# Two weight slots in the expert loop: VectorE copies the next chunk over, ScalarE clears the down product

## The edit

`gu` becomes two slots of four chunks. Slot 1 takes the shared weights during V', and later the next expert's chunks; VectorE copies each chunk from slot 1 into slot 0 before the next tile uses it, or, where the expert stays the same, from slot 0 onto itself. The indices of the gathers now name the next expert: chunks 0 and 1 move in an expert's first tile, chunk 2 in its third and chunk 3 in its fourth, or in its last where it has fewer. Slot 0 covers x^T, which is stored to HBM and read back ahead of the scores. V' is made column by column, with W' in the `lu` buffers. The down weights are gathered in fp32 from the input, without staging, and the down product runs over two halves of its contraction. hb is written with its columns interleaved to fit. ScalarE copies the down product out of PSUM in place of VectorE. In the front, the layer norm's loads and stores move to ScalarE's queue, the cast of w_out and the reloads of A are issued some blocks later, and the router's constants after block 1.

```diff
+        gu = at("gu", 0, [128, 2 * SLOT], BF16)
+        part_of = lambda k, c: gu[:, k * SLOT + c * 8192:k * SLOT + (c + 1) * 8192]
...
-                R = rgb[n] if b < 16 else xT[n] if b < 32 else rga[n] if b < 48 else wT[n]
+                q, (u, n) = b // 4, group(b)
+                L = lu[q % 3] if b < 48 else xT[u]
+                R = rgb[n] if b < 16 else xT[n] if b < 32 else rga[n] if b < 48 else lu[(0, 1, 2, 1)[n]]
...
+                base = SLOT if i < TS else 0
...
+                            c = 2 * part + k // 8
                             if i == 0:
-                                te.wait_ge(s_ld[2 * part + k // 8], 16)
-                            elif i >= TS:
-                                te.wait_ge(s_ld[2 * part + k // 8], 16 * (i - TS + 2))
+                                te.wait_ge(s_gs[c], 16)
+                            elif i == TS:
+                                te.wait_ge(s_g0[c], 16)
+                            elif i > TS:
+                                te.wait_ge(s_cp, 4 * (i - TS - 1) + c + 1)
                         for n in range(2):
-                            o = part * 16384 + k * 1024 + n * 512
+                            o = base + part * 16384 + k * 1024 + n * 512
...
-                for c in range(4):
-                    if c % 2 == 0:
-                        if i == 0:
-                            te.wait_ge(s_ldd[c // 2], 16)
-                        elif i >= TS:
-                            te.wait_ge(s_ldd[c // 2], 16 * (i - TS + 2))
+                for h in range(2):
                     if i == 0:
-                        free(63, c)
-                    else:
-                        te.wait_ge(s_yev, 4 * (i - 1) + c + 1)
-                    for k in range(8):
-                        o = (c // 2) * 8192 + k * 1024 + (c % 2) * 512
-                        last = te.matmul(bank(psB, c), hT[i % 2][:, k * 128:(k + 1) * 128], dn[:, o:o + 512],
-                                         start=(k == 0), stop=(k == 7))
-                    last.then_inc(s_dmm, 1)
+                        te.wait_ge(s_ldd[h], 16)
+                    elif i >= TS:
+                        te.wait_ge(s_ldd[h], 16 * (i - TS + 2))
+                    for c in range(4):
+                        if h == 0:
+                            if i == 0:
+                                free(63, c)
+                            else:
+                                te.wait_ge(s_yev, 4 * (i - 1) + c + 1)
+                        for k in range(4 * h, 4 * h + 4):
+                            o = k * D + c * 512
+                            last = te.matmul(bank(psB, c), hT[i % 2][:, k * 128:(k + 1) * 128], dn[:, o:o + 512],
+                                             start=(k == 0), stop=(k == 7))
+                        if h == 1:
+                            last.then_inc(s_dmm, 1)
+                        elif c == 3:
+                            last.then_inc(s_dh, 1)
...
                 for kt in range(4):
+                    if i == 0:
+                        te.wait_ge(s_xr[kt], 16)
...
+                    ve.tensor_scalar(fc[k][:, :], it[:, :], 2.0 + k, None, op0=ALU.is_lt)
+                    ve.tensor_scalar(fd[k][:, :], it[:, :], 2.0 + k, None, op0=ALU.is_equal)
...
+                for k in range(2):
+                    ve.tensor_mul(fc[k][:, :], fc[k][:, :], lst[:, :])
...
+                for k in range(2):
+                    ve.tensor_add(fc[k][:, :], fc[k][:, :], fd[k][:, :])
...
+                    ve.scalar_tensor_tensor(gidx[:, c * NS:(c + 1) * NS], (eq, eq, fc[0], fc[1])[c][:, :], -OFF,
+                                            rw[c % 2][:, :], op0=ALU.mult, op1=ALU.add)
...
-                ve.tensor_mul(hb[i % 2][:, n * 512:(n + 1) * 512], sil[:, n * 512:(n + 1) * 512],
-                              bank(psA, 2 + n)).then_inc(s_h, 1)
-
-            def y_evac(i):
-                for c in range(4):
-                    ve.wait_ge(s_dmm, 4 * i + c + 1)
-                    if c % 2 == 0 and i > 0:
-                        ve.wait_ge(s_y[c // 2], 16 * i)
-                    ve.tensor_copy(yb[c // 2][:, (c % 2) * 512:(c % 2 + 1) * 512], bank(psB, c)).then_inc(s_yev, 1)
-
+                ve.tensor_tensor(hb[i % 2][:, :].rearrange("t (j p) -> t p j", p=128)[:, 64 * n:64 * n + 64, :],
+                                 sil[:, n * 512:(n + 1) * 512].rearrange("t (p j) -> t p j", j=8),
+                                 bank(psA, 2 + n).rearrange("t (p j) -> t p j", j=8), op=ALU.mult).then_inc(s_h, 1)
...
+            def next_chunk(i, c, at_slot):
+
+                done = (s_gh, s_gmm, s_uh, s_umm)[c]
+                ve.wait_ge(done, i if c % 2 == 0 else 2 * i)
+                ve.wait_ge(s_ld[c], 16 * (i - TS))
+                ve.tensor_copy(part_of(0, c), gu[:, bass.ds(at_slot + c * 8192, 8192)]).then_inc(s_cp, 1)
+
+            words = []
             for i in range(TL + 1):
+                ahead = TS <= i < TL
+                held = []
+                if ahead:
+                    if i == TS:
+                        for w in range(2):
+                            words.append(ve.value_load(slw[0:1, w:w + 1]))
+                    t = i + 1 - TS
+                    first = nc.next_id()
+                    reg = ve.alloc_register(f"slot_of_{i + 1}")
+                    ve.reg_mov(reg, ((words[t // 20] >> (t % 20)) & 1) * SLOT)
+                    at_slot = ve.snap(reg, donate=True, min_val=0, max_val=SLOT)
+                    for c in range(3):
+                        next_chunk(i + 1, c, at_slot)
                 h_mul(i, 0)
                 h_mul(i, 1)
-                if i > 0:
-                    y_evac(i - 1)
+                if ahead:
+                    next_chunk(i + 1, 3, at_slot)
+                    for reg in temporaries(first) + [reg]:
+                        ve.free_register(reg)
...
+                    sc.wait_ge(s_xn, t + 1)
+                    sc.dma_start(out=d_xn[t * 128:(t + 1) * 128, :], in_=xnb[t % 2][:, :]).then_inc(s_xo[t % 2], 16)
+                    if t + 3 < NT:
+                        sc.dma_start(out=xch[t % 3][:, :], in_=i_x[(t + 3) * 128:(t + 4) * 128, :]
+                                     ).then_inc(s_x[t % 3], 16)
+                    sc.wait_ge(s_ht, t + 1)
...
+            def y_half(i, h):
+                for c in (2 * h, 2 * h + 1):
+                    sc.wait_ge(s_dmm, 4 * i + c + 1)
+                    if c % 2 == 0:
+                        if i > 0:
+                            sc.wait_ge(s_y[h], 16 * i)
+                        elif h == 0:
+                            sc.wait_ge(s_evD, dve_evacs(63, 3))
+                    sc.copy(yb[h][:, (c % 2) * 512:(c % 2 + 1) * 512], bank(psB, c)).then_inc(s_yev, 1)
...
-            def stage_piece(e, piece):
-                h = piece
-                gp.dma_start(out=d_wd[e - 1, :, h, :, :].rearrange("p j d -> j p d"),
-                             in_=i_wd[e, :, 1024 * h:1024 * h + 1024].rearrange("(j p) d -> j p d", p=128)
-                             ).then_inc(s_sg[e], 16)
...
-                gp.dma_start(out=dn[:, h * 8192:(h + 1) * 8192].rearrange("p (j d) -> p j d", j=8),
-                             in_=src[:, 1024 * h:1024 * h + 1024].rearrange("(j p) d -> p j d", p=128)
+                gp.dma_start(out=dn[:, h * 8192:(h + 1) * 8192],
+                             in_=src.rearrange("(p j) d -> p (j d)", p=128)[:, h * 8192:(h + 1) * 8192]
...
-                if b in (13, 14, 16, 20):
-                    u = {13: 0, 14: 1, 16: 2, 20: 3}[b]
+                if b in (13, 18, 21, 24):
+                    u = {13: 0, 18: 1, 21: 2, 24: 3}[b]
                     load_a(4 + u, u)
-                if 16 <= b < 20:
-                    r = b - 16
+                if 20 <= b < 24:
+                    r = b - 20
                     gp.dma_start(out=d_wout[512 * r:512 * (r + 1), :],
                                  in_=i_wout[512 * r:512 * (r + 1), :]).then_inc(s_wc[r], 16)
-                if b in (24, 28, 32, 36):
-                    q = 8 + (b - 24) // 4
+                if b in (25, 28, 32, 36):
+                    q = {25: 8, 28: 9, 32: 10, 36: 11}[b]
                     load_q(q, q - 8, 0, 16, s_L[q % 3])
-                if b in STAGE_B:
-                    stage_piece(*pieces[nst])
-                    nst += 1
...
+                if b in (49, 51, 54, 56):
+                    c = {49: 0, 51: 1, 54: 2, 56: 3}[b]
+                    load_gu(1, c, i_swg, i_swu, s_gs[c])
+                if b == 53:
                     load_down(0, i_swd)
-                    load_down(1, i_swd)
-                if b >= 61:
-                    load_gu(b - 61, i_swg, i_swu)
             gp.wait_ge(s_mm, 4 * NBK)
-            load_gu(3, i_swg, i_swu)
+            load_down(1, i_swd)
...
-            def chunk(i, c):
+            def ahead(i, c):
+                t = i - TS
                 if i == TS:
```

(139 more changed lines are left out.)

95 lines of the change are left out of this document (48 added, 47 removed).

## The computation

```python
xn = layernorm(x)                                   # [2048, 2048]
q, k, v = split(xn @ w_qkv.T + b_qkv)               # attention, one head
attn = softmax(q @ k.T / sqrt(2048)) @ v @ w_out.T + b_out
h = rmsnorm(xn) * rms_weight
w = top-2 of softmax(h @ router_w), normalized      # 8 experts
moe = sum_e w[:, e] * ((silu(h @ w_gate[e]) * (h @ w_up[e])) @ w_down[e])
sh = (silu(h @ sw_gate) * (h @ sw_up)) @ sw_down    # shared expert
out = x + attn + moe + sh
```

## The kernel as it stood

| | before |
|---|---|
| time, median of 3 runs | 3219.04 us (3188.11 to 3391.59) |
| span of the profiled execution, slowest core | 3231.2 us |
| spans of the 8 cores | 3125.9 to 3231.2 us |
| PE busy | 2583.8 us (80%) |
| DVE / ACT / POOL busy | 655.1 / 251.3 / 400.7 us |
| DMA, bytes moved | 511.96 MB, mean 158 GB/s |
| chain that ended last | PE 67%, DMA 17%, SPq 10% |

### Profiler output for the unedited kernel

How to read it: one execution, slowest core, us unless ns; L and a number is a source line. 1 busy time by engine, 2 the same in 40 slices (tenths; PEclk the granted TensorE clock), 3 DMA queues, 4 the chain that set the end, 5 groups by cost and what they waited for, 6 DMA issues and landing times.

```text
span 3231.2 us, 31166 instructions; the slowest of 8 cores (3125.9 to 3231.2 us)
## 1 busy us (share of the span) xinstructions
PE 2583.8 (80%) x12219; PEld 1162.7 (36%) x12451; DVE 655.1 (20%) x1044; ACT 251.3 (8%) x291; POOL 400.7 (12%) x394
## 2 busy tenths in 40 slices
PE   4799016999799990399986696886977869899999
PEld 1345002444344440144432242332433424344444
DVE  0443000111101110022111111111211112244445
ACT  0343000010000000000000000000000000000000
POOL 1000000000300000000001131222312223111111
PEclk8899557999899995699998898998988989999999
DMA  9967999524179999833578879788888794776776
GB/s 140 206 218 206 34 151 182 117 64 87 27 93 204 139 135 115 129 95 78 103 136 176 163 182 207 146 204 161 200 194 162 172 184 150 249 233 224 227 230 214
DMA packets 453487, 511.96 MB, mean 158 GB/s; under 512 B 337616, under 2 KB 378720, under 8 KB 434656
## 3 DMA queue, kind: packets, MB, share of 16 engines
q0 software_dynamic: 104752, 247.17, 41.8%
q1 hardware_dynamic: 302032, 154.77, 24.8%
q10 hardware_dynamic: 46560, 108.02, 10.1%
HBM read 1113.42 MB, written 162.57 MB: 395 GB/s over the span
## 4 chain that ended last, share of the span: by engine, by line
PE 67%; DMA 17%; SPq 10%; another core or an unknown queue 4%; issue 2%; DVE 0%; ACT 0%; DVEq 0%; ACTq 0%; POOLq 0%
PE psA L365 21%; PE psA L343 11%; PE psB L343 11%; DMA gu<-w_up,gidx 10%; PE psB L386 10%; SPq L1008 7%; PE psB L419 7%; PE psA L405 6%; DMA gu<-w_up 1%; DMA bo_d<-bos 1%; DMA dn<-w_down 1%; DMA hT<-hb 1%; DMA xch<-x 1%; DMA wT<-W_d 1%
## 5 line engine op out<-in xcount | busy, mean ns | idle before, releaser
L365 PE MATMUL psA<-gu,tokT 128*128 128x512 bf16 x3449 | 826.0, 399 | 343.5 <-DMA gu<-sw_gate 122.3
L365 PEld LDWEIGHTS psA<-gu,tokT 128*128 128x128 bf16 x3520 | 355.9, 102 | 806.5 <-issue 433.5
L386 PE MATMUL psB<-dn,hT 128*128 128x512 bf16 x1725 | 391.4, 382 | 28.6 <-DMA dn<-w_down 13.7
L649 DVE TENSOR_TENSOR hb<-sil,psA 128x512 bf16<-128x512 bf16 x110 | 70.7, 684 | 1119.7 <-PE psA L365 1119.7
L386 PEld LDWEIGHTS psB<-dn,hT 128*128 128x128 bf16 x1760 | 172.7, 98 | 239.1 <-issue 35.7
L343 PE MATMUL psB<-xT,lu 128*128 128x512 bf16 x501 | 116.3, 391 | 155.6 <-DMA xT<-xn_d 154.9
L405 PE MATMUL psA<-xT,tokT 128*128 128x512 bf16 x1005 | 222.6, 379 | 1.0
L419 PE MATMUL psB<-vv,PT 128*128 128x512 bf16 x1002 | 222.1, 379 | 1.2
L657 DVE COPY yb<-psB 128x512 f32<-128x512 f32 x220 | 152.2, 692 | 230.7 <-PE psB L386 223.2
L782 ACT ACTIVATE sil<-psA 128x512 bf16<-128x512 f32 x110 | 59.7, 594 | 1346.8 <-PE psA L365 1307.5
L405 PEld LDWEIGHTS psA<-xT,tokT 128*128 128x128 bf16 x1024 | 100.3, 98 | 120.7
(11 more groups left out here) (145 smaller groups left out, 1321.1 us busy)
## 6 DMA issues: line engine op xcount, KB each, us to landing
y_d<-yb ACTq DMA_DIRECT2D x78, 512.0 KB
wd_d<-w_down POOLq DMA_DIRECT2D x14, 2048.0 KB, 127.5
xch<-x SPq DMA_DIRECT2D x16, 1024.0 KB, 8.8
ysh_d<-yb ACTq DMA_DIRECT2D x32, 512.0 KB
pre<-x SPq DMA_DIRECT2D x16, 1024.0 KB, 5.3
ysh<-ysh_d SPq DMA_DIRECT2D x16, 1024.0 KB
out<-pre ACTq DMA_DIRECT2D x64, 256.0 KB, 8.4
lu<-w_qkv POOLq DMA_DIRECT2D x7, 2048.0 KB, 15.9
```

The lines of the kernel that those rows point to most:

```text
L365: last = te.matmul(bank(psA, 2 * part + n), tokT[i % 3][:, k * 128:(k + 1) * 128], gu[:, o:o + 512], start=(k == 0), stop=(k == 15))
L386: last = te.matmul(bank(psB, c), hT[i % 2][:, k * 128:(k + 1) * 128], dn[:, o:o + 512], start=(k == 0), stop=(k == 7))
L649: ve.tensor_mul(hb[i % 2][:, n * 512:(n + 1) * 512], sil[:, n * 512:(n + 1) * 512], bank(psA, 2 + n)).then_inc(s_h, 1)
```

## Expected

TensorE was taken to set the pace nearly everywhere, the gain being its waits on DMA: 3219 - 110 - 140 - 60 + 15 = 2924 us, then 2900 with a slightly higher clock; range 2790 to 3070.

## Measured

Faster: a run takes 4.6% less time than it did.

The changed kernel is faster: ratio to the kernel before 0.9537, 95% interval 0.9427 to 0.9646. The median of its four runs is 3158.39 us, but in two of them (3280.25 and 3360.14 us) at least one whole die ran at a granted clock near 0.8; the other two, 3021.58 and 3036.52 us, are what the ratio rests on. The profiled execution is that of 3021.58 us.

A forecast was written before the change was run, and what follows sets the result against it.

The forecast's parts named there:

- Shared weights, 110 us forecast: Before the shared tiles: issuing these weights during V', into their own slot, wins 110 of the 122 us TensorE waits.
- Front, 60 us forecast: Before the expert tiles: the constants' 20 us of waiting go, and about 40 us of the x^T wait.
- cannot start earlier: In the front: the transposes of x^T cannot start earlier, so only about 40 us of the x^T wait go.
- Routed tiles, 140 us forecast: Routed stage: fetching the next expert's gate and up chunks early removes most of 181 us of waits; 140 are won.
- I leave 40 us of new waits there: Routed stage: allowance of 40 us for down halves that keep a single slot, are read in fp32 and queue.
- stays small even if its strides slow it: Routed tiles: the multiply into hb, 684 ns before, stays small even with strided writes.
- queue behind two chunks: Routed stage: down halves queue behind two chunks in an expert's first tile, within the 40 us of new waits.
- Clock: Whole kernel: with steadier work the granted clock rises a little, taking the forecast from 2924 to 2900 us.
- Copies of the chunks into the slot in use: Routed tiles: 38 tiles x 4 copies of 8192 bf16 elements stay hidden if one takes under about 5 us.
- The rival, 3450 us: Routed stage: bf16 copies at the fp32 rate take 9.2 us each, the stage 390 us longer; slower given 0.09.
- ScalarE clearing PSUM: ACT takes over the clearing with room to spare; no time of its own in the sum.
- Bringing x^T back ahead of the scores, 15 us: At the end: reading x^T back may cost 15 us.

## Review

### Why the prediction was right in direction and wrong in size

The forecast was 2900 us with a range of 2790 to 3070 and a gain of about 10%. The measured gain is 4.6% (ratio 0.9537, 0.9427 to 0.9646); 3158.39 us, the median of the four runs, lies above the range, and the two times that the ratio rests on, 3021.58 and 3036.52 us, lie inside it, near its upper end. That these two lie inside is in part luck: the routed tiles lost 30 us where 140 were to be won, and the rest of the kernel gave 219 us where 155 were forecast. Point by point:

**Shared weights, 110 us forecast: right.** With the shared expert's gate and up weights loaded during the V' blocks (the last part of the front), into a slot of their own, the wait for them (130 us in the mean of the cores, 122 on the core of the profile) went to nothing. This is the larger part of the gain.

**Front, 60 us forecast: about right in sum, by two errors that cancel.** The wait for the transposed x (x^T) fell from 112 to 26 us in the mean of the cores, by 86 where 40 were forecast, and the wait of 20 us for the constants went. The forecast gave the cast of w_out and the reloads of A, which no longer ran beside the transposes, as the reason, and said that the transposes "cannot start earlier". The later ones did: the last was issued at 379 us and not at 462 in the mean of the cores, since the layer norm no longer stood still for its loads (2 us of waits against 113) once its loads and stores had left the queue that issues the transposes. Both changes are in the kernel, and no run separates them. In exchange new waits came: 21 us in the mean for VectorE's clearing of a block (33 on the slowest core), and 58 us against 34 for the first weights. In all the part up to the first expert product went from 1264 to 1083 us: 181 us gained, where 170 were forecast with the shared weights. These gains are read from the two traces; no run put the old order of the front back.

**Routed tiles, 140 us forecast: this is the step that failed.** The forecast said that most of the 181 us of waits for gate and up chunks go (they did, to zero) and that "I leave 40 us of new waits there" for the down weights. In place of the 40 us the down product waited, in the mean of the cores, 175 us for gathered down weights, where it had waited 5, and 54 us for the transposed hb (silu(gate) times up), where it had waited 10. So the 39 routed tiles took 1113 us, where they had taken 1083, and the 55 expert tiles together 1438 against 1433. The second slot moved the wait from the double-buffered operand to the one that stayed single. Three things made the new waits larger than 40 us:

- *The fp32 reads, the largest cause that a run measured.* The down weights kept one buffer, each half of it free only from its last use in one down product to its first in the next, with one gate and up product of 14 us between. Into that gap come 8.4 MB of fp32 per expert, where before 4.2 MB of staged bf16 came. With the gathers reading half the bytes (bf16 rows) the expert tiles took 1350 us, 88 less, ratio 0.9338; with no down weights moved at all, 1338 us, ratio 0.9293. So reading bf16 rows gives nearly all that moving nothing gives; whether the bytes, the cast or the place of the rows in memory does it, no run separates. The forecast named both facts, the single slot and fp32, and put too small a price on them; it gave no working for its 40 us.
- *The interleaved multiply.* The forecast said that the multiply into hb "stays small even if its strides slow it". That was wrong: 684 ns became 2540 ns, and with the plain multiply put back the expert tiles took 1383 us, 55 less, ratio 0.9348. VectorE had time to spare (1035 us busy of 3020), but the multiply stands in its order between the copies of the third and the fourth chunk, and GpSimd issues the down gathers after that last copy; the wait for these gathers fell from 175 to 129 us.
- *One queue.* A gather whose indices are all out of bounds moves nothing, and yet here it was done only when the loads ahead of it were. The forecast counted the queue for an expert's first tile alone, where the down halves "queue behind two chunks". With no down weights moved 87 us of such waits stayed, of 94 in the changed kernel, 38 of them at the end of the expert tiles behind the 8 MB of V' (the values for the attention). Simply issuing the down gathers ahead of each tile's chunks cut the wait for them to 69 us but made the chunks late: the expert tiles took 1564 us and the gain was gone (ratio 1.0042, 0.9962 to 1.0121).

The wait for hb has another source, which no run took away: with the plain multiply it stayed at 62 us. In the trace VectorE's copies themselves wait 129 us for gate and up chunks on the slowest core, and the multiply stands behind three of them. The down product at 1582.69 us waited 8.0 us for hb, just after copies that had waited 12.0 and 9.8 us for gate chunks.

The costs do not add up as they stand, since each was measured alone and they share the same waits.

**Clock: right over the kernel, not in the routed tiles.** Steadier work was to raise it a little. The mean granted clock over the span was 0.898 to 0.913 on the eight cores before and is 0.928 to 0.941 after. On the slowest cores it rose in the shared tiles, from 0.96 to 1.00; in the routed tiles, where idle time remained, it was 0.90 and is 0.89. There a down product of 32 matmuls takes 8.3 to 9.7 us after a wait of 5 us or more, and 7.07 without one. What the clock alone gave back no run shows.

**Copies of the chunks into the slot in use: right.** One was to stay under 5 us; it takes 2.34 us, and no gate or up product waits for one. The rival, 3450 us by the fp32 rate of 2048 elements in 2291 ns, fell with that. The Trainium skill (VectorE: DVE Perf Modes, section "Side-by-side: where the cycles go for N=2048 bf16") gives four elements per cycle of 0.96 GHz for a bf16 copy within SBUF, which for 8192 elements is an estimate of 2.1 us and a small start; the trace's 2.34 us agrees.

**ScalarE clearing PSUM: right.** With the down product's copies out of PSUM back on VectorE the ratio was 0.9424 (0.9374 to 0.9474) and the expert tiles took 1450 us: no difference that stands clear of that between executions.

**Bringing x^T back ahead of the scores, 15 us: mis-sized.** TensorE waited nowhere for it. What held the end of the expert tiles was the load of V' ahead of two empty down gathers, 42.6 us on the slowest core. With that load issued last, the wait went and others took its place: expert tiles and scores together were 1865 us, against 1859.

The measured outcome in one line: 181 us from the front, most of it the shared weights loaded a stage earlier and the rest mainly x^T transposed sooner, 25 us from the shared tiles, and a loss of 30 us in the routed tiles, whose 195 us of chunk waits became waits for down weights, now read in fp32 (175 us; with bf16 rows in their place the expert tiles took 88 us less), and for hb (54 us).

### What to carry to other kernels

When one of several operands gets a second buffer, the price to work out is that of the operand that keeps one: bytes over rate against the gap between its last reader and its next, not against the length of a tile. A prefetch that nobody needed yet delayed here what stood behind it in the same queue, empty transfers too, and a copy that waited for it delayed everything behind it on its engine; look along the order of each queue and engine, not at its busy share. And an operation made nearly four times slower on an engine with time to spare can still cost, if a transfer is issued behind it.

### What the runs showed of the hardware

- The multiply of 512 columns took 684 ns with its columns in order and 2540 ns with sil and PSUM still read in order and hb written in steps of 128 elements, 256 bytes. The Trainium skill (SBUF — State Buffer, section "Door 1: The DMA port swizzle") says that SBUF has lines of 16 bytes and that each access that crosses to a new line pays a penalty. With steps of 256 bytes every write comes to a new line, so it points the same way, but no run here varies the step.
- An indirect DMA takes GpSimd 0.99 us to issue; those of the gate chunks, mostly issued while VectorE copies, took 2.35 us in the mean and up to 2.9, those of the up chunks, issued between copies, 0.99. On the slowest core 67 of the 76 gate gathers were issued beside a running chunk copy, and 62 of them took over 1.2 us; the other nine took 0.99. In the kernel before, without such copies, both kinds took 0.99. The Trainium skill (GPSIMD Engine Reference, section "8. Key points") says that GpSimd shares its SBUF interfaces with VectorE, and the trace agrees with that.
- A down gather with all indices out of bounds, issued in the changed kernel at 2160 us behind an up chunk, was counted as landed at 2201.5 us, together with that chunk.
